# Identity transposes as TensorE's first work, and small moves in the middle of a decoder layer

## The chip, the cores and the metric

The kernel runs on the eight cores of one Trainium2 chip, one batch entry per core, with no traffic between cores. The metric is the device time of the slowest core in microseconds. Engines are named as in the profile: PE (TensorE), DVE (VectorE), ACT (ScalarE), POOL (GpSimd), SP (SyncE, which here issues nearly all transfers).

## What is computed

One decoder layer with three residual steps, for 512 tokens of width 512 per core. Cut to what matters:

```python
x = x + rwkv(layernorm(x))            # K, V, R = mixed tokens @ Wk, Wv, Wr; scan over time; sigmoid(R)*wkv @ Wo
x = x + cross_attention(layernorm(x), ctx)   # 77 context tokens, 16 heads; then relu(o @ W1 + b1) @ W2 + b2
x = x + int8_linear(layernorm(x))     # per-token scale, rounding, product with int8 weights, scale, bias
```

## The kernel before, in words

The kernel is written out by hand in Bass: each engine has one program, in a fixed order, and engines wait on one another through semaphores. Nothing is rescheduled; what stands first on an engine runs first.

The 512 tokens are handled in two halves (`h`) of 256, each made of two groups of 128 tokens. Where the change touches it, the program goes like this.

**The start.** SP issues the loads in one queue: `x` of groups 0 and 1, `columns` (the per-channel vectors), `ctx_wk` (77 context tokens and the key weight side by side, so a row is 77 + 512 values for each of three chunks), the twelve pieces of `w_mix`, the rest of `x`, and then the later weights. DVE normalizes the first two groups, PE transposes them (`mix_transposes(0)`, L281), ACT copies them to `xnT` and DVE and ACT mix neighbouring tokens into `xm`. PE then computes the context keys (`context_keys`, L303, 24 records on TensorE for 12 products in float32) and starts on the units (`project`, L295): a unit is a set of 128 channels of one half, with K, V and R products of eight records each. DVE's first scan (`maxima(0)`, L599) waits for the K and V products of unit 0. Eight units follow one another through PE, DVE, ACT and POOL.

**`keep_clock`** (L272) is a loop of transposes of the 128x128 identity into a bank of PSUM that nobody reads. Its counts are `START_ROUNDS`, `MIX_ROUNDS` and `END_ROUNDS`: ahead of `mix_transposes(0)`, ahead of `context_keys`, and ahead of the last group's quantized transposes. Before, they are 0, 0 and 16. PE's first wait of all is for the identity, which POOL builds (L1215).

**The middle.** For the two halves PE runs: scores of half 0 for group 0 and group 1 (L369 to L371), the context values (`context_values`, L311), `transposes(1)` (L337, the second half's normalized tokens), `queries(1)` (L350 to L352), then `attend(0)` (L382, L391), `hidden(0, ...)` (L417 to L419) with `scores(1, 0)` and `scores(1, 1)` among them, and `mlp` (L455 to L457). For each set of scores DVE takes the maximum per head (`highest`, L682), scales it to `offset` (L686) and subtracts; ACT takes the exponentials. `scores(1, 1)` writes over the banks that hold `scores(1, 0)`, so it waits for DVE to have read them and for ACT's first exponentials of group (1, 0).

DVE splits the second weight of the feed-forward block into a high and a low part (`split_weights`, L653, eight pieces of 128x512) between `split_o(0)` and `highest(1, 0)`. POOL adds the bias `b2` to the four groups of `x` (`add_bias`, L1197) and then makes the low parts of the hidden values (`split_h`, L1188).

**The end.** PE runs the 16 rounds of `keep_clock`, then the transposes of the last group (L469), for which DVE must have rounded that group (L760). DVE scales the product of the third group (L789), then takes the transposed values out of PSUM (L771), PE multiplies (L490), and the last stores leave.

Of the kernel before, what the change touches and what calls it, by code (L numbers as in the profile page):

```python
# [11 lines left out]
F32 = mybir.dt.float32  # L12
# [5 lines left out]
ALU = mybir.AluOpType  # L18
AX = mybir.AxisListType

P = 128
CORES = 8
T, C = 512, 512
M, TD = 77, 384
H = 16
HD = C // H
FF = 2 * C
NC = C // P
NS = T // P
ND = TD // P  # L30
# [3 lines left out]
TT = 256  # L34
SUB = TT // P
LAST = NS - 1
START_ROUNDS, MIX_ROUNDS, END_ROUNDS = 0, 0, 16
COLS = slice(0, C // 2), slice(C // 2, C)
COLUMNS = 7 * NC + NF
HALVES = T // TT  # L40
# [18 lines left out]
K, V, R = range(3)  # L59
# [22 lines left out]
def decoder(nc, a):  # L82
    with ExitStack() as ctx:
# [3 lines left out]
        def sem(name):  # L87
# [5 lines left out]
        columns = sb("columns", [P, COLUMNS])  # L93
# [46 lines left out]
             ("num", [P, TT], F32), ("den", [P, TT], F32)])  # L140
        (ht, h_hi, raw8), (ctx_wk, wv, bv) = overlay(
            nc, ctx, [("ht", [P, H_SLOTS, 2, TT], F32), ("h_hi", [P, NF, TT], F32R), ("raw8", [P, NC, C // 4], I32)],
            [("ctx_wk", [P, ND, M + C], F32), ("wv", [P, ND, C], F32), ("bv", [P, C], F32)])
        (h_lo,), (rw,) = overlay(nc, ctx, [("h_lo", [P, NF, TT], F32R)], [("rw", [P, HALVES, NC, TT], F32)])


# [85 lines left out]
        @block.sync  # L232
        def _(sp):
            for g in range(SUB):
                sp.dma_start(x[:, g], a["x"][g * P:(g + 1) * P, :]).then_inc(x_loaded[g], 16)
            sp.dma_start(columns[:], a["columns"]).then_inc(columns_loaded, 16)
            sp.dma_start(ctx_wk[:], a["ctx_wk"]).then_inc(ctx_loaded, 16)

            for d in range(NC):
                for m in (K, V, R):  # L240
                    sp.dma_start(w_mix[:, d, m], a["w_mix"][d, :, m]).then_inc(mix_loaded[m][d], 16)
                if d == 0:
                    for g in range(SUB, NS):
                        sp.dma_start(x[:, g], a["x"][g * P:(g + 1) * P, :]).then_inc(x_loaded[g], 16)
            sp.dma_start(wo[:], chunks(a["WoT"])).then_inc(wo_loaded, 16)
            sp.dma_start(wq_raw[:], chunks(a["xWq"])).then_inc(wq_loaded, 16)
            sp.dma_start(wv[:], chunks(a["xWv"])).then_inc(wv_loaded, 16)
            sp.dma_start(bv[:], a["bv"].partition_broadcast(P)).then_inc(wv_loaded, 16)
            sp.dma_start(w1_raw[:], chunks(a["xW1"])).then_inc(w1_loaded, 16)
            sp.dma_start(b2[:], a["b2"].partition_broadcast(P)).then_inc(b2_loaded, 16)  # L250

            sp.wait_ge(full[R], UNITS)
            sp.dma_start(w2_raw[:], chunks(a["xW2"])).then_inc(w2_loaded, 16)

            sp.wait_ge(rw_ready, UNITS)
            sp.dma_start(qscale[:], a["q_scale"].partition_broadcast(P)).then_inc(q_loaded, 16)
            sp.dma_start(qbias[:], a["q_bias"].partition_broadcast(P)).then_inc(q_loaded, 16)
            sp.wait_ge(key_full, 1)
            sp.wait_ge(value_ready, 1)
            sp.dma_start(raw8[:], chunks(a["q_wT"])).then_inc(q_loaded, 16)  # L260
            for g, n in ((0, 0), (1, 0), (2, 0), (LAST, 0), (LAST, 1)):
                cols = bank_lin[g][n][1]
                sp.wait_ge(out_ready[g + n], 1)
                sp.dma_start(a["out"][g * P:(g + 1) * P, cols], x[:, g, cols]).then_inc(out_stored, 16)
            sp.wait_ge(out_stored, 16 * len(out_ready))

        @block.tensor
        def _(pe):
# [30 lines left out]
            def context_keys():  # L299
                pe.wait_ge(ctx_loaded, 16)  # L300
                for d in range(NC):
                    for c in range(ND):
                        last = nc.tensor.matmul(bank_r[1][:, d * M:(d + 1) * M], ctx_wk[:, c, M + d * P:M + (d + 1) * P], ctx_wk[:, c, 0:M],  # L303
                                                start=(c == 0), stop=(c == ND - 1))
                last.then_inc(key_full, 1)

# [218 lines left out]
            output(1, 1, range(NC))  # L525
            context_values(range(1))
            scores(0, 1)
            context_values(range(1, ND))
            transposes(1)
            queries(1)  # L530
            attend(0)
            hidden(0, range(2))
# [22 lines left out]
        def _(dve):  # L555
# [121 lines left out]
            def highest(h, s):  # L677
# [3 lines left out]
                view = bank_s[:, :, 0:HM].rearrange("p c (h m) -> p c h m", m=M)  # L681
                nc.vector.tensor_reduce(smax[:, s, :].rearrange("p (c h) -> p c h", c=NC), view, AX.X, ALU.max  # L682
                                        ).then_inc(smax_ready, 1)
                dve.wait_ge(smax_ready, n + 1)
                need(dve, exp_ready, n - SUB + 1)
                nc.vector.tensor_scalar(offset[:, s, :], smax[:, s, :], -SCALE, None, ALU.mult).then_inc(offset_ready, 1)  # L686
# [120 lines left out]
                statistics(0, g)  # L807
            for g in range(SUB):
                normalize(0, g)
            dve.wait_ge(wexp_ready, 1)  # L810
            nc.vector.tensor_scalar(decay[:], wexp[:], -1.0, None, ALU.mult).then_inc(decay_ready, 1)
            nc.vector.tensor_scalar(room[:], bonus[:], -1.0, BONUS_CAP, ALU.mult, ALU.add).then_inc(decay_ready, 1)
            nc.vector.tensor_scalar(tm_less[:], tm[:, 0:R], -1.0, None, ALU.add).then_inc(decay_ready, 1)
            dve.wait_ge(init_ready, 3)
            dve.wait_ge(decay_ready, 3)
            first_difference()
            mix(0, (K, V))
            maxima(0)
            key_gaps(0)
            for g in range(SUB, NS):  # L820
# [24 lines left out]
                    mix(1, (V,))  # L845
            last_result()
            highest(0, 0)
            add_mixed(SUB)
            statistics(1, SUB)
            shift(0, 0)  # L850
# [3 lines left out]
            normalize(1, LAST)  # L854
            highest(0, 1)
            split_x(1)
            shift(0, 1)
            for s in range(SUB):
                invert(0, s)
# [8 lines left out]
            split_weights(w2_raw, w2_hi, w2_lo, w2_hi_ready, 0, w2_ready, range(NF))  # L868
            for s in range(SUB):
                highest(1, s)  # L870
                shift(1, s)
                invert(1, s)
                first_probabilities(1, s)
# [29 lines left out]
        def _(act):  # L903
# [140 lines left out]
            def copy_quantized(g):  # L1044
                act.wait_ge(qt_full, g + 1)
                need(act, lin_full, g - SUB + 1)
                nc.scalar.activation(xqT[:, g % SUB], bank_qt[g % SUB], ACT.Copy).then_inc(qt_copied, 1)

            act.wait_ge(const_ready, 3)
            zeros = zero[:].unsqueeze(2).to_broadcast([P, NC, HM])  # L1050
            nc.scalar.activation(keys_hi[:], zeros, ACT.Copy).then_inc(hi_zeroed, 1)
            nc.scalar.activation(keys_lo[:], zeros, ACT.Copy).then_inc(lo_zeroed, 1)
            act.wait_ge(columns_loaded, 16)
            nc.scalar.activation(wexp[:], decay_log[:], ACT.Exp).then_inc(wexp_ready, 1)
            copy_transposed(0)
            weigh_difference(0)
            copy_keys()
            act.wait_ge(decay_ready, 3)
            for n in range(UNITS):
# [34 lines left out]
        def _(pool):  # L1094
# [131 lines left out]
            for n in range(UNITS):  # L1226
# [6 lines left out]
                if n == 2:  # L1233
                    mix_gate(1)
                if n == 5:
                    split_weights(wq_raw, wq_hi, wq_lo, wq_hi_ready, 0, range(NC), wq_ready)
                    for g in range(SUB):
                        deviations(1, g)
                if n + 1 < UNITS:
                    gaps(n + 1)  # L1240
                numerator(n)
# [10 lines left out]
            probabilities(0, 1)  # L1252
            split_hidden_weights(range(3, 4))
            pool.wait_ge(b2_loaded, 16)
            for g in range(NS):
                add_bias(g, 1, b2, biased)
            split_h(0, range(4))
            probabilities(1, 0)
            probabilities(1, 1)
            for g in range(SUB):  # L1260
# [60 lines left out]
```

## Time and profile before

| what | us |
|---|---|
| median of 3 runs (176.16 to 176.38) | 176.25 |
| the profiled execution, its own time | 175.28 |
| its span, first to last instruction, on the slowest core (core 1) | 173.5 |
| spans of the eight cores | 172.0 to 173.5 |
| PE busy on core 1 | 155.7 (90%) |
| DVE, POOL, ACT busy | 123.1, 103.7, 86.3 |

The span is what the trace shows; 1.78 us lie around it in the profiled execution. Rows are read on core 1 unless they say otherwise. A record of TensorE overlaps the one behind it, so its cost in a row of records is the distance of their starts and not its duration.

### The profile page before, as it was taken

What the parts mean: (1) busy time and instruction counts of PE and PEld (TensorE: products, weight loads), DVE (VectorE), ACT (ScalarE), POOL (GpSimd) and SP (SyncE); (2) the same over time, 40 slices, a digit from 0 to 9 for tenths busy, and PEclk for the clock granted to TensorE, in tenths of its full rate; (3) what the DMA queues carried; (4) which work ended last, traced back from release to release, by engine and by line L of the source; (5) the groups of instructions that cost most, each with busy time, mean ns of one, the idle gap of its engine ahead of it and who ended that gap; (6) DMA issues with size and microseconds to landing.
All of it is one profiled execution on the core that took longest, in us unless ns stands there. A gap on an engine that the chain in (4) does not pass through costs nothing.

```text
span 173.5 us, 2685 instructions; the slowest of 8 cores (172.0 to 173.5 us)
## 1 busy us (share of the span) xinstructions
PE 155.7 (90%) x922; PEld 127.8 (74%) x922; DVE 123.1 (71%) x227; ACT 86.3 (50%) x228; POOL 103.7 (60%) x123
## 2 busy tenths in 40 slices
PE   0469999999999989999979999987999999999890
PEld 0369888887864878965649759987887599889770
DVE  1690189999995799999799849976588180037872
ACT  8154266284872072675455679539604718630120
POOL 1380676989989984867256997603644405281451
PEclk9999999999999999999999999999999999999999
DMA  6899999980000000494000200000000000003003
GB/s 138 197 304 330 337 284 307 278 281 2 0 0 4 0 0 0 135 329 140 4 0 0 62 4 0 2 0 4 0 0 0 0 4 0 0 4 121 0 0 123
DMA packets 7453, 14.72 MB, mean 85 GB/s; under 512 B 656, under 2 KB 1424, under 8 KB 7440
## 3 DMA queue, kind: packets, MB, share of 16 engines
q1 hardware_dynamic: 7440, 14.56, 27.8%
q8 instruction: 7, 0.11, 0.3%
q14 instruction: 6, 0.05, 0.1%
HBM read 13.51 MB, written 1.05 MB: 84 GB/s over the span
## 4 chain that ended last, share of the span: by engine, by line
PE 53%; DVE 25%; issue 8%; ACT 5%; DMA 5%; POOL 1%; SPq 1%; DVEq 0%; POOLq 0%; ACTq 0%
PE bank_s L295 12%; DVE w_lo L653 5%; DMA ctx_wk<-in_ctx_wk 5%; PE bank_r L326 4%; PE bank_r L457 4%; PE bank_r L455 4%; PE bank_r L456 4%; PE bank_r L303 3%; PE bank_s L391 3%; PE bank_s L382 2%; PE bank_m L417 2%; DVE smax L682 2%; PE bank_m L418 2%; PE bank_m L419 2%; DVE sums L619 2%
## 5 line engine op out<-in xcount | busy, mean ns | idle before, releaser
L295 PE MATMUL bank_s<-xm,w_mix 128*128 128x256 f32 x192 | 44.7, 394 | 0.1
L295 PEld LDWEIGHTS bank_s<-xm,w_mix 128*128 128x128 f32 x192 | 37.9, 199 | 6.3 <-issue 0.5
L1188 POOL TENSOR_TENSOR h_lo<-ht,h_hi 128x512 fp32r<-128x512 f32 x8 | 11.0, 1379 | 21.5 <-ACT h_hi L1024 21.4
L1099 POOL TENSOR_TENSOR rstd<-vareps,neghalf 128x1 f32<-128x1 f32 x12 | 7.6, 632 | 18.6 <-DVE vareps L558 15.3
L417 PE MATMUL bank_m<-oT_hi,w_hi 128*128 128x256 f32 x64 | 18.4, 287 | 0.0
L418 PE MATMUL bank_m<-oT_lo,w_hi 128*128 128x256 f32 x64 | 17.9, 280 | 0.0
L419 PE MATMUL bank_m<-oT_hi,w_lo 128*128 128x256 f32 x64 | 17.9, 280 | 0.0
L923 ACT ACTIVATE k<-bank_s 128x256 f32<-128x256 f32 x8 | 3.1, 384 | 25.5 <-DVE eb L605 25.5
L983 ACT ACTIVATE prob<-bank_s,offset 128x77 f32<-128x77 f32 x32 | 9.9, 340 | 8.1 <-DVE offset L686 8.1
L1174 POOL TENSOR_TENSOR w_lo<-w_raw,w_hi 128x512 fp32r<-128x512 f32 x8 | 11.7, 1477 | 2.0 <-ACT w_hi L946 1.3
L417 PEld LDWEIGHTS bank_m<-oT_hi,w_hi 128*128 128x128 f32 x64 | 12.0, 188 | 0.9 <-issue 0.8
L641 DVE RECIPROCAL den<-den 128x256 f32<-128x256 f32 x7 | 12.3, 1753 | 0.2
L418 PEld LDWEIGHTS bank_m<-oT_lo,w_hi 128*128 128x128 f32 x64 | 12.1, 188 | 0.0
L419 PEld LDWEIGHTS bank_m<-oT_hi,w_lo 128*128 128x128 f32 x64 | 12.0, 188 | 0.0
L455 PE MATMUL bank_r<-w_hi,h_hi 128*128 128x512 f32 (+1 forms) x32 | 11.9, 373 | 0.0
L457 PE MATMUL bank_r<-w_lo,h_hi 128*128 128x512 f32 (+1 forms) x32 | 11.8, 367 | 0.0
L456 PE MATMUL bank_r<-w_hi,h_lo 128*128 128x512 f32 (+1 forms) x32 | 11.7, 364 | 0.0
L801 DVE TENSOR_TENSOR x<-x,xn 128x512 f32<-128x512 f32 x2 | 2.3, 1186 | 11.9 <-POOL xn L1210 11.9
L996 ACT ACTIVATE probT<-bank_s 77x512 f32<-77x512 f32 x12 | 6.7, 589 | 8.1 <-PE bank_s L382 8.1
L326 PE MATMUL bank_r<-wo,rw 128*128 128x512 f32 x24 | 10.6, 592 | 0.0
L567 DVE BATCH_NORM_STATS2 stats<-x 128x6 f32<-128x512 f32 x11 | 7.6, 692 | 3.2 <-DMA x<-in_x 2.9
L1179 POOL TENSOR_TENSOR prob<-prob,sinv 128x616 f32<-128x616 f32 x4 | 6.1, 1521 | 6.3 <-DVE sinv L705 6.3
(185 smaller groups left out, 427.3 us busy)
## 6 DMA issues: line engine op xcount, KB each, us to landing
w_raw<-in_xW SPq DMA_DIRECT2D x2, 2048.0 KB, 14.6
w_mix<-in_w_mix SPq DMA_DIRECT2D x12, 256.0 KB, 9.5
x<-in_x SPq DMA_DIRECT2D x4, 256.0 KB, 6.2
wo<-in_WoT SPq DMA_DIRECT2D x1, 1024.0 KB, 12.8
wq_raw<-in_xWq SPq DMA_DIRECT2D x1, 1024.0 KB, 15.1
ctx_wk<-in_ctx_wk SPq DMA_DIRECT2D x1, 883.5 KB, 7.9
wv<-in_xWv SPq DMA_DIRECT2D x1, 768.0 KB, 15.6
out<-x SPq DMA_DIRECT2D x3, 256.0 KB, 2.1
```

The source lines that it names most:

```text
L295: last = nc.tensor.matmul(bank_unit(m, n % 2), w_mix[:, d, m, c, :], xm[:, h, m, c, :], start=(c == 0), stop=(c == NC - 1))
L326: last = nc.tensor.matmul(bank_out[h][s][:], rw[:, h, d, r], wo[:, d, :], start=(d == 0), stop=(d == NC - 1))
L417: nc.tensor.matmul(out, w1_hi[:, c, cols], oT_hi[:, c, :], start=(c == 0), stop=False)
L418: nc.tensor.matmul(out, w1_hi[:, c, cols], oT_lo[:, c, :], start=False, stop=False)
L419: last = nc.tensor.matmul(out, w1_lo[:, c, cols], oT_hi[:, c, :], start=False, stop=(c == NC - 1))
L455: nc.tensor.matmul(bank[:, cols], h_hi[:, e, r], w2_hi[:, e, cols], start=(e == 0), stop=False)
L456: nc.tensor.matmul(bank[:, cols], h_lo[:, e, r], w2_hi[:, e, cols], start=False, stop=False)
L457: last = nc.tensor.matmul(bank[:, cols], h_hi[:, e, r], w2_lo[:, e, cols], start=False, stop=(e == NF - 1))
L641: nc.vector.reciprocal(inverse(n), den[:]).then_inc(inv_ready, 1)
L983: last = nc.scalar.activation(prob[:, s, head], bank_s[:, c, col:col + M], ACT.Exp, scale=SCALE, bias=offset[:, s, head:head + 1], accum_o ...
L1174: nc.gpsimd.tensor_tensor(w1_lo[:, i, cols], w1_raw[:, i, cols], w1_hi[:, i, cols].bitcast(F32), ALU.subtract).then_inc(w1_ready, 1)
L1188: nc.gpsimd.tensor_tensor(h_lo[:, 2 * i:2 * i + 2, :], ht[:, i % H_SLOTS], h_hi[:, 2 * i:2 * i + 2, :].bitcast(F32), ALU.subtract).then_in ...
```

## The change

Three things change together.

1. `keep_clock` runs 22 rounds as PE's first work and 14 rounds between the first token transposes and the key product, and at the end 10 in place of 16.
2. Transfers and the start: `columns` is issued by ACT, as its first instruction, and no longer by SP ahead of `ctx_wk`; the context part of a row of `ctx_wk` is padded from 77 to 80 values; DVE no longer waits for `wexp` before it mixes, and ACT computes `wexp` behind its own part of the mixing.
3. The middle: `transposes(1)` stands ahead of the last two context-value products on PE; `offset` of group (0, 1) is computed on DVE behind `split_x(1)`; POOL splits the last quarter of Wq behind the two `deviations` of the second layernorm; and POOL's `add_bias` for groups 2 and 3 comes between the second and third `split_h`.

```diff
-START_ROUNDS, MIX_ROUNDS, END_ROUNDS = 0, 0, 16
+START_ROUNDS, MIX_ROUNDS, END_ROUNDS = 22, 14, 10
...
-            [("ctx_wk", [P, ND, M + C], F32), ("wv", [P, ND, C], F32), ("bv", [P, C], F32)])
+            [("ctx_wk", [P, ND, MP + C], F32), ("wv", [P, ND, C], F32), ("bv", [P, C], F32)])
...
-            sp.dma_start(columns[:], a["columns"]).then_inc(columns_loaded, 16)
             sp.dma_start(ctx_wk[:], a["ctx_wk"]).then_inc(ctx_loaded, 16)
...
             scores(0, 1)
+            transposes(1)
             context_values(range(1, ND))
-            transposes(1)
...
             highest(0, 1)
             split_x(1)
+            offsets(0, 1)
             shift(0, 1)
...
+            act.dma_start(columns[:], a["columns"]).then_inc(columns_loaded, 16)
             act.wait_ge(const_ready, 3)
...
-                    split_weights(wq_raw, wq_hi, wq_lo, wq_hi_ready, 0, range(NC), wq_ready)
+                    split_weights(wq_raw, wq_hi, wq_lo, wq_hi_ready, 0, range(NC - 1), wq_ready)
                     for g in range(SUB):
                         deviations(1, g)
+                    split_weights(wq_raw, wq_hi, wq_lo, wq_hi_ready, 0, range(NC - 1, NC), wq_ready)
...
-            for g in range(NS):
+            for g in range(SUB):
                 add_bias(g, 1, b2, biased)
-            split_h(0, range(4))
+            split_h(0, range(2))
+            for g in range(SUB, NS):
+                add_bias(g, 1, b2, biased)
+            split_h(0, range(2, 4))
```

On PE, at the very start of its program (a row is an instruction as written, output tile and inputs, and how often it repeats; a float32 product is two records in the trace):

```order
 L267 UNCONDITIONAL_BRANCH
+L272 MATMUL bank_s<-ident 128x128 x22
 L281 MATMUL bank_m<-ident,xn 128x128 x8
+L272 MATMUL bank_s<-ident 128x128 x14
 L303 MATMUL bank_r<-ctx_wk 128x77 x12
 L295 MATMUL bank_s<-xm,w_mix 128x256 x20
```

Two blocks of rounds come in, one ahead of the eight transposes of tokens and one between them and the keys.

On PE, behind the scores of group (0, 1), where the second half's tokens are transposed for the queries:

```order
 L370 MATMUL bank_s<-keys_hi,q_lo 128x308
 L371 MATMUL bank_s<-keys_lo,q_hi 128x308
+L337 MATMUL bank_m<-ident,xn 128x128 x8
 L311 MATMUL bank_r<-wv,ctx_wk 77x512 x2
-L337 MATMUL bank_m<-ident,xn 128x128 x8
 L350 MATMUL bank_m<-xT_hi,wq_hi 128x256
 L351 MATMUL bank_m<-xT_lo,wq_hi 128x256
```

The eight transposes move ahead of the two products of context values.

On POOL, in the stretch of the first half's feed-forward block, before the change:

```order
L1179 TENSOR_TENSOR prob<-prob,sinv 128x616
L1174 TENSOR_TENSOR w_lo<-w_raw,w_hi 128x512 x2
L1197 TENSOR_TENSOR x<-x,b 128x512 x4
L1188 TENSOR_TENSOR h_lo<-ht,h_hi 128x512 x4
L1179 TENSOR_TENSOR prob<-prob,sinv 128x616 x2
```

and with the change, at the same place (line numbers are ten higher):

```order
L1189 TENSOR_TENSOR prob<-prob,sinv 128x616
L1184 TENSOR_TENSOR w_lo<-w_raw,w_hi 128x512 x2
L1207 TENSOR_TENSOR x<-x,b 128x512 x2
L1198 TENSOR_TENSOR h_lo<-ht,h_hi 128x512 x2
L1207 TENSOR_TENSOR x<-x,b 128x512 x2
L1198 TENSOR_TENSOR h_lo<-ht,h_hi 128x512 x2
L1189 TENSOR_TENSOR prob<-prob,sinv 128x616 x2
```

Two of the four bias additions move behind the first two low parts of the hidden values.

## Rows read from the trace of the kernel before

**Rows 1.** Cores: span, mean granted clock of TensorE; the lowest clock of the eight.

```profile
core 3: 172.0 us, clock 0.996
```

**Rows 2.** Stretches: length, busy and records of PE, PEld, DVE, ACT, POOL; clock, DMA share, GB/s.

```profile
26.20:68.90 42.70, 42.10 (x187) 33.64 (x186) 39.00 (x66) 21.38 (x55) 36.42 (x49) 1.00 0.29 88
...
118.10:163.30 45.20, 44.94 (x308) 38.12 (x308) 23.90 (x52) 19.55 (x50) 20.29 (x17) 1.00 0.03 13
```

**Rows 3.** PE records by line: ns least/median/most, first and last start in us.

```profile
L281 PE MATMUL bank_m<-ident,xn x8: 417/421/474, 6.6 to 8.2; 128*128 128x128 f32 x8
...
L303 PE MATMUL bank_r<-ctx_wk x24: 418/418/498, 10.1 to 15.0; 128*128 128x77 f32 x24
...
L295 PE MATMUL bank_s<-xm,w_mix x10: 634/634/717, 15.3 to 19.2; 128*128 128x256 f32 x10
...
L295 PE MATMUL bank_s<-xm,w_mix x27: 379/379/379, 20.2 to 25.8; 128*128 128x256 f32 x27
...
L272 PE MATMUL bank_s<-ident x16: 272/272/273, 165.3 to 167.0; 128*128 128x128 f32 x16
```

**Rows 4.** Chain that ended last, at the start: start, length, what; core 1, then core 6.

```profile
1.64 0.42 SPq L236
...
2.10 7.91 DMA ctx_wk<-in_ctx_wk
...
2.11 8.37 DMA ctx_wk<-in_ctx_wk
```

**Rows 5.** Timeline of the start: start, length, engine, line, operation, tiles; idle before, releaser.

```profile
1.28 0.29 POOL L1215 TENSOR_SCALAR_AFFINE_SELECT ident<-ident 128x128 f32<-128x128 f32 x1 [0.21 <-POOL lneps L1213]
...
17.12 3.53 POOL L1164 TENSOR_TENSOR keys_lo<-keysT,keys_hi 32x308 fp32r<-32x308 f32 x4 [4.07 <-ACT keys_hi L957]
...
21.22 0.69 DVE L599 TENSOR_TENSOR_SCAN pp<-decay,bank_s 128x256 f32<-128x256 f32 x1 [8.25 <-PE bank_s L295]
```

**Rows 6.** Timeline, 86 to 90 us; last, the four `offset` by line (columns as rows 3).

```profile
86.14 1.88 PE L311 MATMUL bank_r<-wv,ctx_wk 128*77 128x512 f32 x4
86.28 0.55 DVE L574 TENSOR_SCALAR xn<-x,mv,rstd 128x512 f32<-128x512 f32 x1 [0.67 <-POOL rstd L1099]
86.74 1.43 DVE L682 TENSOR_REDUCE smax<-bank_s 128x16 f32<-128x1232 f32 x1
...
89.34 1.27 DVE L667 TENSOR_TENSOR xT_lo<-bank_m,xT_hi 128x512 fp32r<-128x512 f32 x2
...
90.08 0.39 PE L350 MATMUL bank_m<-xT_hi,wq_hi 128*128 128x256 f32 x1 [1.18 <-DVE xT_lo L667]
...
L686 DVE TENSOR_SCALAR offset<-smax x4: 178/1093/1218, 80.1 to 121.9; 128x16 f32<-128x16 f32 x4
```

**Rows 7.** Timeline, 102 to 118 us; third, the splits of W2 by line.

```profile
102.00 5.48 POOL L1197 TENSOR_TENSOR x<-x,b 128x512 f32<-128x512 f32 x4
...
104.67 9.16 DVE L653 TENSOR_TENSOR w_lo<-w_raw,w_hi 128x512 fp32r<-128x512 f32 x8
...
L653 DVE TENSOR_TENSOR w_lo<-w_raw,w_hi x8: 675/1162/1780, 104.7 to 113.2; 128x512 fp32r<-128x512 f32 x8
...
109.66 3.02 POOL L1188 TENSOR_TENSOR h_lo<-ht,h_hi 128x512 fp32r<-128x512 f32 x2 [2.19 <-ACT h_hi L1024]
...
110.70 0.30 PE L371 MATMUL bank_s<-keys_lo,q_hi 128*128 128x308 f32 x1
...
113.76 1.42 DVE L682 TENSOR_REDUCE smax<-bank_s 128x16 f32<-128x1232 f32 x1
...
118.14 0.38 PE L369 MATMUL bank_s<-keys_hi,q_hi 128*128 128x308 f32 x1 [1.50 <-ACT prob L983]
```

**Rows 8.** Timeline, 165 to 168 us: the end.

```profile
165.92 0.49 DVE L760 TENSOR_SCALAR prob<-xn,qr 128x512 f32<-128x512 f32 x1
...
166.33 0.74 DVE L789 SCALAR_TENSOR_TENSOR xn<-bank_r,qs,qscale 128x512 f32<-128x512 f32 x1
...
167.51 0.42 DVE L771 TENSOR_SCALAR xqT<-bank_s 128x256 bf16<-128x256 f32 x1 [0.45 <-PE bank_s L469]
```

More of the change, by code:

```diff
@@ L24 @@
 M, TD = 77, 384
+MP = 80
 H = 16
@@ L302, in context_keys @@
                     for c in range(ND):
-                        last = nc.tensor.matmul(bank_r[1][:, d * M:(d + 1) * M], ctx_wk[:, c, M + d * P:M + (d + 1) * P], ctx_wk[:, c, 0:M],
+                        last = nc.tensor.matmul(bank_r[1][:, d * M:(d + 1) * M], ctx_wk[:, c, MP + d * P:MP + (d + 1) * P], ctx_wk[:, c, 0:M],
                                                 start=(c == 0), stop=(c == ND - 1))
@@ L683, in highest, with offsets @@
                                         ).then_inc(smax_ready, 1)
+            def offsets(h, s):
+                n = SUB * h + s
                 dve.wait_ge(smax_ready, n + 1)
@@ L809, in _ @@
                 normalize(0, g)
+            dve.wait_ge(columns_loaded, 16)
+            nc.vector.tensor_scalar(tm_less[:], tm[:, 0:R], -1.0, None, ALU.add).then_inc(decay_ready, 1)
+            dve.wait_ge(init_ready, 3)
+            first_difference()
+            dve.wait_ge(decay_ready, 1)
+            mix(0, (K, V))
             dve.wait_ge(wexp_ready, 1)
@@ L812, in _ @@
             nc.vector.tensor_scalar(room[:], bonus[:], -1.0, BONUS_CAP, ALU.mult, ALU.add).then_inc(decay_ready, 1)
-            nc.vector.tensor_scalar(tm_less[:], tm[:, 0:R], -1.0, None, ALU.add).then_inc(decay_ready, 1)
-            dve.wait_ge(init_ready, 3)
             dve.wait_ge(decay_ready, 3)
-            first_difference()
-            mix(0, (K, V))
             maxima(0)
@@ L847, in _ @@
             highest(0, 0)
+            offsets(0, 0)
             add_mixed(SUB)
@@ L870, in _ @@
                 highest(1, s)
+                offsets(1, s)
                 shift(1, s)
@@ L1052, in _ @@
             nc.scalar.activation(keys_lo[:], zeros, ACT.Copy).then_inc(lo_zeroed, 1)
+            copy_transposed(0)
             act.wait_ge(columns_loaded, 16)
+            weigh_difference(0)
             nc.scalar.activation(wexp[:], decay_log[:], ACT.Exp).then_inc(wexp_ready, 1)
-            copy_transposed(0)
-            weigh_difference(0)
             copy_keys()
@@ L1312 @@
     cores = [shared | {"in_x": np.ascontiguousarray(given["x"][b]), "in_ctx_wk": np.ascontiguousarray(
-        np.concatenate([inner(given["ctx_768"][b].T), inner(given["L0_xattn_Wk"])], axis=2))} for b in range(CORES)]
+        np.concatenate([inner(np.pad(given["ctx_768"][b].T, ((0, 0), (0, MP - M)))), inner(given["L0_xattn_Wk"])],
+                       axis=2))} for b in range(CORES)]
     nc = bacc.Bacc("TRN2", target_bir_lowering=False)
```

## The prediction

> **What bounds the kernel now.** I read the cores first: on no core is the mean granted clock below 0.996 [rows 1], so nothing throttles the array once it has its full clock. The stretches come next: from 26 to 69 us PE is busy for 42.10 of 42.70 us, and from 118 to 163 us for 44.94 of 45.20 [rows 2]. The kernel is a queue of TensorE work, and what takes time off PE's queue ahead of 26 us, or out of its few waits behind it, should move the end by as much. The clock column reads 1.00 in every stretch, but the records themselves say when the array was slow. The reader should look at the distances of starts, line by line. A product of 256 columns takes (19.2 - 15.3) / 9 = 0.43 us early and (25.8 - 20.2) / 26 = 0.215 us later: the array ran at the lower of its two levels (1.2 GHz) until about 19.6 us and at the upper (2.4 GHz) from there. The keys ahead of them take (15.0 - 10.1) / 23 = 0.213 us each at the lower level. A transpose of 128x128 takes 0.23 us there ((8.2 - 6.6) / 7, with a short wait inside) and (167.0 - 165.3) / 15 = 0.113 us at the upper level [rows 3]. PE was busy without a break from 10.05 us, first with keys, and the level rose some 4.3 us behind the first product.
>
> The chain of waits names what starts this: SP issues `ctx_wk` at 2.10 us, it lands 7.91 us later at 10.01, and on core 6 at 10.48, the latest landing of the eight [rows 4]. DVE sat idle for 8.25 us until the first scan at 21.22 [rows 5], so its mixing was long done. Then I looked for PE's waits. Two matter: 1.18 us ahead of the second half's queries [rows 6] and 1.50 us ahead of the scores of (1, 1) [rows 7]. Last comes the tail [rows 8].
>
> **The start.** The identity is ready at 1.57 us [rows 5]. 22 rounds at the lower level take 22 x 0.213 = 4.7 us, to about 6.3 us, and PE's first token transpose waits for its tokens until 6.6 [rows 3]: the rounds are hidden in idle time. No row shows whether transposes alone bring the upper level. Products brought it 4.3 us after the first of them, and the 22 rounds keep PE busy for 4.7; I take it that the level rises at the end of the rounds or in the token transposes behind them. Those then end near 8.0, 14 rounds cost 14 x 0.113 = 1.6 us, PE is free at 9.6, and the wait for `ctx_wk` covers them. If the weights landed at 9.5, that cover would be gone and the rounds would cost 0.1.
>
> From the landing on, the 24 key records take 24 x 0.113 = 2.7 us in place of 5.2 (I take for them the price of the transpose, as the two cost the same at the lower level), and the 16 records of K and V take 16 x 0.215 = 3.4 us in place of the 5.8 from 15.3 until just ahead of the scan. With keys at 10.05 the first scan starts near 10.05 + 2.7 + 3.4 + 0.17 = 16.3 instead of 21.22: 4.9 us. Core 6 would be 0.47 us later; the columns' issue, which holds `ctx_wk` back by 2.10 - 1.64 = 0.46 us in SP's queue [rows 4], is gone for all cores, and I let the two cancel. The bounds are 4.4 (no landing moves) and 5.4 (core 1's landing gains all of it). What the padding does to the transfer no row shows; I give it nothing.
>
> What could eat the 4.9? On POOL the four parts of `split_keys` last from 17.12 to 20.65 [rows 5], until 5.2 us behind the end of the keys, and POOL's first `ea` is queued behind them. They would now end near 17.9, while the scan ends at 17.0: `ea` is 0.9 us late. DVE uses it behind the second scan, one unit (24 x 0.215 = 5.2 us) later, so this is absorbed. DVE now waits for `columns` itself ahead of the mixing, but ACT issues them at once and nothing asks for them before the tokens are transposed; the issue (0.42 us) delays ACT's zero fills, for which only the key split waits. From unit 0 on all engines follow PE, so the whole 4.9 us moves to the end.
>
> **The middle.** Two of its edits reach PE. First, `transposes(1)`. PE begins the value products at 86.14, right behind the scores of (0, 1), and the tokens are normalized only at 86.83 [rows 6]. PE now waits 0.7 us there, with the value products and the queries queued behind; it transposes until 87.7 and does the value products (1.88 us with their tail, some 1.7 without) until 89.45. DVE, which sat on `offset` for up to 1.22 us, now splits first: the maximum ends at 88.17, `xT_lo` takes 0.64 each, and the first is there at 88.8. So the queries start at 89.45 instead of 90.08: 0.6 us. The upper bound is 0.9, if the value products are faster at that place. The lower is nothing: `offset` of (0, 1) comes 0.25 us later than before, and its exponentials stand ahead of the transposes of probabilities.
>
> Second, POOL's bias additions. Four of them run from 102.00 to 107.48, just when DVE splits W2 from 104.67 to 113.83. DVE's eight pieces take 0.68 us at best and 1.78 at worst, and the long ones are those beside POOL's work [rows 7]. Behind the last piece stands the maximum of (1, 0) at 113.76, then `offset`, ACT's exponentials, and PE's wait of 1.50 us, which ends at 118.14. With two additions moved, POOL is idle from 104.7 until the first hidden values near 109, and DVE's pieces, at 0.68 each, are done near 110. The maximum then waits for the scores themselves, which PE finishes at 111.0: 2.7 us sooner than 113.76. Of this a late `offset` beside POOL's moved additions takes back up to 1.0 (1.22 against 0.18 us [rows 6]). 1.7 is more than the wait of 1.50, so I take 1.4; the bounds are 0 and 1.5. The third low part on POOL, now behind the moved additions, was due only behind the exponentials.
>
> The split of Wq and the order of `wexp` cost nothing: DVE normalizes only behind a scan that PE feeds, and POOL's `ea` waits for the same scan.
>
> **The end.** Ten rounds instead of 16 free PE at 165.3 + 1.1 = 166.4, as the rounding ends (166.41). DVE, busy with the third group's product until 167.07, takes the transposes at 167.1 instead of 167.51 [rows 8]: 0.4 us, between 0 and 0.6.
>
> **The sum.** 4.9 + 0.6 + 1.4 + 0.4 = 7.3 us. The profiled execution, with a span of 173.5, took 175.28; it would take 168.0. The median of the runs is 176.25, which is 0.97 above it, and this is the scale that will be measured: 169.0.
>
> **The rivals.**
>
> *Transposes don't raise the clock.* The rounds then run at the lower level: the 22 stay hidden, but 14 x 0.213 = 3.0 us from 8.4 on end at 11.4, and the keys start 1.35 us late and slow. If the level rises when it does now, half of that comes back (0.7 us lost); if the rise moves along, 1.35 is lost; I take 1.0. The other parts still give 2.4: 176.25 + 1.0 - 2.4 = 174.85. For it: neither the eight token transposes from 6.6 us nor PE's 5.2 us of keys brought the upper level [rows 3]. Against it: eight are few, and the keys are another kind of work. Chance 0.17.
> The Trainium skill speaks for this rival: "TensorE: Matmul & The Clock Gate", Part 4, says that transposes do not engage the full clock the way products do. By that rule the time would be this rival's 174.85; the trace has no long stretch of transposes at the lower level that would decide it.
>
> *The level rises, but late on one core.* If it comes only during the 14 rounds, these cost up to 3.0 us instead of 1.6 and the keys start up to 1.35 us late, though fast: 169.0 + 1.4 = 170.4. The slowest of eight cores sets the time, so one suffices. Chance 0.10.
>
> *The middle gives nothing.* POOL's work is only moved, and DVE may meet it elsewhere: 169.0 + 2.0 = 171.0. Chance 0.12.
>
> *The clock falls again.* Eight cores are dense for longer. If the array goes back to the lower level for a while later on, each microsecond of work in that stretch costs one more (0.43 against 0.215). From 7.3 us of such work on the gain is gone; with 10 us the time is 176.25 + 2.7 = 178.95. Against it: a mean of 0.996 at the least, with PE as busy from 26 us on as it will be [rows 1, 2]. Chance 0.05.
>
> **How the numbers follow.** The forecast has 0.56. The late rise, the idle middle and most of the first rival (0.12 of 0.17) are faster too: 0.56 + 0.10 + 0.12 + 0.12 = 0.90. Of the first rival 0.03 ends within 0.2%, which is about what a measurement of this kernel can tell from no change, and 0.02 above it; with the falling clock, slower is 0.07. The upper bounds add to 5.4 + 0.9 + 1.5 + 0.6 = 8.4, or 167.8; I go to 167.4 for the transfer, whose gain no row bounds. Up to 172.2 lie the late rise and the idle middle, both at their bounds; these two and the forecast hold 0.78, and a corner of the first rival the rest.
>
> **What would show it.** In the changed profile: rounds from about 1.6 us at 0.21 us apart and later at 0.11; key records 0.11 apart from the first; products of unit 0 at 0.215 and a first scan near 16.3. If the keys still stand 0.21 apart and begin past 11, the first rival is true. The queries of half 1 should wait under 0.3 us behind the value products, the scores of (1, 1) hardly at all, and the W2 splits should mostly take 0.68 us. If PE is idle for more than a microsecond in all in the units, what I let POOL absorb was not absorbed, and I am wrong there.

## The result and the profile after

| what | before | after |
|---|---|---|
| median, us | 176.20 (4 runs, 175.01 to 176.38) | 169.53 (4 runs, 169.21 to 170.24) |
| ratio to the runs of before | | 0.9664, interval 0.9624 to 0.9704 |
| profiled execution; span of its slowest core | 175.28; 173.5 (core 1) | 169.21; 167.4 (core 6) |
| first scan (L599), mean of the eight cores and range | 20.46 (19.80 to 21.22) | 16.20 (15.84 to 16.84) |
| from the first scan to the end of the last product (L490), mean | 147.78 | 145.66 |
| from there to the end of the span, mean and range | 4.46 (4.36 to 4.57) | 5.15 (4.47 to 5.78) |

The kernel is faster, by 5.9 us by the ratio. Medians and ratios here and below leave out slow executions, those in which the cores of one die took over 1% longer at a lower granted clock: three of run 2's six (172.60 to 173.73 us) and one of run 12's six (190.57 us). The last three rows split the execution into three stretches that add up on each core, and they are the measure in every experiment below: a start that is 4.26 us shorter, a middle 2.12 shorter, and a tail 0.69 longer. The prediction had 4.9 for the first, 2.4 for the second, and no word on the third.

First the start, on the timeline of PE on the slowest core after the change (start, length, engine, line, tiles, count; in brackets the idle time ahead and who ended it):

```profile
1.63 4.95 PE L272 MATMUL bank_s<-ident 128*128 128x128 f32 x22 [1.63 <-POOL ident L1225]
6.54 1.69 PE L281 MATMUL bank_m<-ident,xn 128*128 128x128 f32 x8
8.07 1.69 PE L272 MATMUL bank_s<-ident 128*128 128x128 f32 x14
9.60 2.80 PE L303 MATMUL bank_r<-ctx_wk 128*128 128x77 f32 x24
12.23 8.84 PE L295 MATMUL bank_s<-xm,w_mix 128*128 128x256 f32 x40
```

A row's length holds the last record whole, so the distance of starts is (4.95 - 0.47) / 21 = 0.213 us in the 22 rounds, the lower level, and (1.69 - 0.27) / 13 = 0.109 in the 14, the upper one. The keys stand (2.80 - 0.28) / 23 = 0.11 us apart from the first, where [rows 3] had 0.213, and the products of unit 0 (8.84 - 0.38) / 39 = 0.217. No idle time stands ahead of the keys here: `ctx_wk` had landed at 9.15 us and the keys waited for the end of the 14 rounds, 0.45 us. It is the same on cores 2 and 4 (0.7 and 0.6 us); on the other five PE waits for the landing. On core 7 the rise falls within the 22 rounds:

```profile
1.63 4.08 PE L272 MATMUL bank_s<-ident 128*128 128x128 f32 x22 [1.63 <-POOL ident L1225]
```

4.08 us for 22 is too little for 0.213 each and too much for 0.109: it fits some 15 at the lower level, to about 4.7 us. By the records of clock and starts the granted clock rises at 4.66 to 6.23 us on five cores, within the 22 rounds, and at 7.62 to 7.71, in the transposes of tokens, on three. Before the change it rose at 16.97 to 19.85. The first scan follows at 16.00 on core 6:

```profile
16.00 0.69 DVE L599 TENSOR_TENSOR_SCAN pp<-decay,bank_s 128x256 f32<-128x256 f32 x1 [3.02 <-PE bank_s L295]
```

Then the stretch of units that [rows 2] shows, moved with the scan (columns as there):

```profile
21.00:63.70 42.70, 41.49 (x184) 33.09 (x183) 39.07 (x64) 21.14 (x54) 35.93 (x49) 1.00 0.39 119
```

PE is idle for 1.21 us, where it was 0.60. All of what is new stands ahead of one group of records, the transposes of half 0. The timeline of PE, DVE and POOL there:

```profile
57.92 1.09 PE L337 MATMUL bank_r<-ident,xn 128*128 128x128 f32 x8 [1.14 <-DVE xn L574]
...
56.22 1.65 DVE L574 TENSOR_SCALAR xn<-x,mv,rstd 128x512 f32<-128x512 f32 x2
...
54.94 1.27 POOL L1165 TENSOR_TENSOR wq_lo<-wq_raw,wq_hi 128x512 fp32r<-128x512 f32 x1
56.16 0.62 POOL L1134 TENSOR_TENSOR ea<-pp 128x256 f32<-128x256 f32 x1
56.95 0.64 POOL L1137 TENSOR_TENSOR e<-k,pp 128x256 f32<-128x256 f32 x1 [0.17 <-ACT k L932]
```

The fourth low part of Wq holds POOL until 56.2, its `ea` and `e` then run beside DVE's two normalizations, and these take 1.65 us together; the same wait of PE was 0.54 before. The rest of the middle came out as forecast. These rows answer to [rows 6]: the wait has moved from the queries to the transposes and halved.

```profile
82.24 1.09 PE L337 MATMUL bank_m<-ident,xn 128*128 128x128 f32 x8 [0.58 <-DVE xn L574]
83.17 1.02 PE L311 MATMUL bank_r<-wv,ctx_wk 128*77 128x512 f32 x2
...
83.62 1.29 DVE L667 TENSOR_TENSOR xT_lo<-bank_m,xT_hi 128x512 fp32r<-128x512 f32 x2
84.83 0.17 DVE L690 TENSOR_SCALAR offset<-smax 128x16 f32<-128x16 f32 x1
```

And these to [rows 7]: every split of W2 takes 0.69 us (the first row is the line's summary: least, median and most ns), the maximum waits for PE's scores and not for DVE's own queue, and the scores of (1, 1) wait for nothing.

```profile
L653 DVE TENSOR_TENSOR w_lo<-w_raw,w_hi x8: 681/686/689, 99.4 to 103.7; 128x512 fp32r<-128x512 f32 x8
...
105.86 1.44 DVE L682 TENSOR_REDUCE smax<-bank_s 128x16 f32<-128x1232 f32 x1 [1.51 <-PE bank_s L371]
107.33 1.09 DVE L690 TENSOR_SCALAR offset<-smax 128x16 f32<-128x16 f32 x1
...
111.29 0.30 PE L369 MATMUL bank_s<-keys_hi,q_hi 128*128 128x308 f32 x1
```

Of [rows 8], DVE now takes the transposed values right behind the third group's product, with no wait:

```profile
159.47 0.74 DVE L793 SCALAR_TENSOR_TENSOR xn<-bank_r,qs,qscale 128x512 f32<-128x512 f32 x1
...
160.13 0.41 DVE L775 TENSOR_SCALAR xqT<-bank_s 128x256 bf16<-128x256 f32 x1
```

Last the tail. The summary of the stores on core 6 says how many us lie between issue and landing (least, median, most):

```profile
DMA to landing us min/median/max: 2.1/2.3/3.8
```

The 3.8 are the last store's. The view of the DMA queues from 163.0 to 167.5 us (packets, MB, share of 16 engines' time) has beside the stores' own packets one of instructions, and 2.9% of 16 x 4.5 us is 2.1 us for this packet alone, from 163.9 to 166.0 us:

```profile
q14 instruction: 1, 0.01, 2.9%
```

All but 18 packets of the last store are done by 164.7 us. These 18 start one behind another only when the packet of instructions has ended. This is the queue of the stores from 164.8 to 167.4 us:

```profile
q1 hardware_dynamic: 18, 0.02, 1.8%
```

The same two views of before, on core 1 and from 170.2 to 173.5 us, are these: 2.5 us at most, and 0.7% of 16 x 3.3, or 0.4 us, for the packet.

```profile
DMA to landing us min/median/max: 2.0/2.1/2.5
```

```profile
q14 instruction: 1, 0.01, 0.7%
```

### The profile page after: what moved, and what is told of

The parts are those of the page before. It is cut to its first block, busy times and chain, and to the rows that moved or that the text cites. A ratio compares the mean times of both kernels' runs of the same rounds, so it can differ in the third digit from the quotient of the medians.

```text
span 167.4 us, 2745 instructions; the slowest of 8 cores (166.3 to 167.4 us)
## 1 busy us (share of the span) xinstructions
PE 155.9 (93%) x950; PEld 129.0 (77%) x952; DVE 119.0 (71%) x227; ACT 86.2 (51%) x228; POOL 102.7 (61%) x123
## 3 DMA queue, kind: packets, MB, share of 16 engines
HBM read 13.51 MB, written 1.05 MB: 87 GB/s over the span
## 4 chain that ended last, share of the span: by engine, by line
PE 65%; DVE 19%; issue 9%; POOL 3%; ACT 1%; DVEq 0%; POOLq 0%; ACTq 0%
PE bank_s L295 12%; PE bank_m L417 5%; PE bank_m L418 5%; PE bank_m L419 5%; PE bank_r L326 4%; PE bank_r L455 4%; PE bank_r L456 4%; PE bank_s L272 4%; PE bank_r L457 4%; PE bank_s L382 3%; PE bank_s L391 3%; DVE sums L619 2%; DVE pp L599 2%; DVE den L627 2%; PE bank_r L303 2%
## 5 line engine op out<-in xcount | busy, mean ns | idle before, releaser
L295 PE MATMUL bank_s<-xm,w_mix 128*128 128x256 f32 x192 | 42.4, 380 | 0.1
L295 PEld LDWEIGHTS bank_s<-xm,w_mix 128*128 128x128 f32 x192 | 36.2, 190 | 5.7 <-issue 0.5
L1184 POOL TENSOR_TENSOR w_lo<-w_raw,w_hi 128x512 fp32r<-128x512 f32 x8 | 10.6, 1352 | 1.9 <-ACT w_hi L955 1.2
L1028 ACT ACTIVATE ht<-bank_m,columns 128x256 f32<-128x256 f32 x16 | 6.7, 471 | 6.1 <-PE bank_m L419 6.1
## 6 DMA issues: line engine op xcount, KB each, us to landing
wq_raw<-in_xWq SPq DMA_DIRECT2D x1, 1024.0 KB, 16.3
```

What stands on the lines that cost most here:

```text
L295: last = nc.tensor.matmul(bank_unit(m, n % 2), w_mix[:, d, m, c, :], xm[:, h, m, c, :], start=(c == 0), stop=(c == NC - 1))
L1184: nc.gpsimd.tensor_tensor(w1_lo[:, i, cols], w1_raw[:, i, cols], w1_hi[:, i, cols].bitcast(F32), ALU.subtract).then_inc(w1_ready, 1)
```

## The experiments

All have the kernel before beside them on the same chip. "Scan", "stretch" and "tail" are the three measures of the table above, means of eight cores unless a core is named.

| run | median us | ratio to before (interval) | scan | stretch | tail |
|---|---|---|---|---|---|
| changed kernel | 169.53 | 0.9664 (0.9624 to 0.9704) | 16.20 | 145.66 | 5.15 |
| 1, no rounds at the start | 173.91 | 0.9912 (0.9888 to 0.9935) | 20.16 | 145.69 | 5.03 |
| 2, the 22 alone | 172.71 | 0.9822 (0.9788 to 0.9856) | 17.99 | 145.66 | 4.39 |
| 3, the 14 alone | 170.99 | 0.9744 (0.9725 to 0.9763) | 18.05 | 145.66 | 4.73 |
| 4, rounds alone, in the kernel before | 171.15 | 0.9758 (0.9738 to 0.9778) | 16.10 | 147.86 | 4.44 |
| 5, Wq in one piece | 169.53 | 0.9642 (0.9608 to 0.9676) | 16.00 | 145.10 | 5.28 |
| 6, bias additions back | 170.85 | 0.9722 (0.9696 to 0.9749) | 16.22 | 146.91 | 4.91 |
| 7, transposes back | 170.25 | 0.9681 (0.9655 to 0.9707) | 16.24 | 146.28 | 5.27 |
| 8, all engines wait for the store | 168.36 | 0.9596 (0.9561 to 0.9631) | 16.19 | 145.71 | 4.22 |
| 9, 5 and 8 together | 167.82 | 0.9579 (0.9557 to 0.9602) | 16.32 | 145.09 | 4.25 |
| 10, 5 and DVE's wait alone | 169.18 | 0.9659 (0.9638 to 0.9680) | 16.25 | 145.15 | 5.27 |
| 11, changed kernel again | 169.86 | 0.9695 (0.9667 to 0.9724) | 16.11 | 145.64 | 5.11 |
| 12, 16 rounds at the end | 169.27 | 0.9683 (0.9654 to 0.9711) | 16.24 | 146.22 | 4.81 |

**1. No rounds at the start.**

```diff
-START_ROUNDS, MIX_ROUNDS, END_ROUNDS = 22, 14, 10
+START_ROUNDS, MIX_ROUNDS, END_ROUNDS = 0, 0, 10
```

> The changed kernel without the 22 and the 14 rounds (START_ROUNDS and MIX_ROUNDS at 0, END_ROUNDS at 10). Theory A, the rounds bring the upper level early: without them the keys stand 0.21 us apart again, the level rises at 15 to 20 us, the first scan starts near 21 us instead of 15.8 to 16.8, and the time is about 4.4 to 5.2 us above the changed kernel's 169.5: 174 to 175 us. Theory B, the earlier columns, the padding or DVE's new order moved the start: the first scan stays below 18 us and the time below 171.5 us. Either way the units' waits (transposes of half 0 at 1.1 us, scores of (1, 1) with none) should be those of the changed kernel.

Theory A. The keys on the slowest core (7) stand (5.40 - 0.42) / 23 = 0.217 us apart again, and its first scan is at 21.08:

```profile
9.72 5.40 PE L303 MATMUL bank_r<-ctx_wk 128*128 128x77 f32 x24 [1.20 <-DMA ctx_wk<-in_ctx_wk]
```

The stretch stays at 145.69, so the rounds touch nothing but the start: they are worth 0.9912 - 0.9664 of 176.2, or 4.4 us.

**2. The 22 without the 14.** (22, 0, 10.)

> The changed kernel with the 22 rounds and without the 14. Theory A, the 22 rounds and the token transposes behind them are enough, and the level once risen stays: the keys begin when the context weights land (9 to 10.3 us), 0.11 us apart, and the time is that of the changed kernel, 169.5 us within 0.3. Theory B, in the pause between the token transposes (done near 8) and the landing the array falls back: the keys or the products behind them run at 0.21 or 0.43 us on at least one core, and the time is 171 to 174.5 us, as the slowest core sets it. Theory C, on the cores where the level rose only at 7.6 us in the changed kernel it needs more work to rise: the same time as B, but the records of those cores never show the upper level ahead of the keys.

Theory B, on five of the eight cores. The timeline of PE on core 3:

```profile
1.63 4.67 PE L272 MATMUL bank_s<-ident 128*128 128x128 f32 x22 [1.63 <-POOL ident L1225]
...
9.62 5.40 PE L303 MATMUL bank_r<-ctx_wk 128*128 128x77 f32 x24 [1.72 <-DMA ctx_wk<-in_ctx_wk]
```

Its stretches, with the columns of [rows 2] (the granted clock is the third value from the right):

```profile
9.30:19.50 10.20, 9.88 (x35) 8.98 (x36) 3.35 (x10) 4.55 (x13) 5.62 (x9) 0.50 1.00 324
19.60:24.00 4.40, 4.40 (x22) 3.88 (x21) 2.92 (x9) 1.80 (x5) 2.48 (x4) 1.00 0.99 296
```

Its level had risen at 5.9 us: the transposes of tokens run 0.11 us apart. Behind them PE stands still for 1.72 us until the weights land, and from 9.3 to 19.5 us the granted clock is 0.50. Its first scan is at 20.91, no better than without any rounds. The level fell likewise on cores 0, 4, 6 and 7. On these five cores the pause ahead of the keys is 0.56 to 1.96 us; on cores 0 and 6 the level fell only behind it, among the keys. It did not fall on cores 1, 2 and 5, with pauses of 0.71 to 1.14. The row of core 1 for comparison:

```profile
9.45 2.90 PE L303 MATMUL bank_r<-ctx_wk 128*128 128x77 f32 x24 [0.71 <-DMA ctx_wk<-in_ctx_wk]
```

What decides between these cores stays open. It is not the length of this pause alone, as core 0 lost the level behind 0.56 us and core 2 kept it over 1.14, and it is not the core: in the fastest execution, 171.47 us, the cores with the lowest mean clock (0.975 to 0.983) are 2, 6 and 7. What follows is that the 14 rounds earn 172.71 - 169.53 = 3.2 us by the medians and 2.8 by the ratios, though they mostly fill a wait: they hold the level over it. On all eight cores of the changed kernel, and in the traces of runs 4 to 12, which have both blocks too, the granted clock, once risen, does not fall before the last product has ended.

**3. The 14 without the 22.** (0, 14, 10.)

> The changed kernel with the 14 rounds and without the 22. Theory A, any continuous run of transposes raises the level: eight token transposes and 14 rounds from 6.3 us take 22 x 0.213 = 4.7 us, to 11.0, the level rises at their end or just behind, the keys start at 11 instead of 9.3 to 10.3 and are fast: 170.2 to 171 us. Theory B, the rise needs work from early on, or products: the keys start at 11 at 0.21 us, the first scan comes near 21 us, and the time is 174 to 176 us.

Theory A. On the slowest core (1) the 14 rounds run at the lower level and the keys begin at 12.04, mostly fast:

```profile
9.05 3.19 PE L272 MATMUL bank_s<-ident 128*128 128x128 f32 x14
12.04 3.06 PE L303 MATMUL bank_r<-ctx_wk 128*128 128x77 f32 x24
```

The level rises at 10.4 to 13.0 us, on four cores ahead of the first key and on four within the first 1.1 us of the keys. The 22 early rounds are worth the remaining 1.5 us.

**4. The rounds alone**, in the kernel before: (22, 14, 16) and nothing else of the change.

> The kernel before with 22 and 14 rounds and nothing else changed (END_ROUNDS stays 16). Theory A, the start is worth 4.4 to 5.2 us and needs only the rounds: 176.2 - 4.8 = 171.4 us, and the middle and the end (the scores of (1, 1) wait 1.5 us again, the second half's queries 1.2) cost the 2.5 us that then are missing against the changed kernel, less the 0.6 us that its transposes of half 0 lose: 171.4 us against 169.5. Theory B, the earlier columns and the padding carry a part of the start: the first scan is above 17.3 us on the slowest core, and the time above 172 us.

Theory A: 171.15 us, a ratio of 0.9758. The scan is at 16.10, as with the whole change, so the earlier `columns` and the padded rows give nothing here. The rest of the change is worth 1.7 us by the ratios (0.0094 of 176) and 1.4 by the three measures: a stretch 2.20 shorter, a tail 0.71 longer. The waits of the middle are back, on the slowest core (5):

```profile
85.68 0.39 PE L350 MATMUL bank_m<-xT_hi,wq_hi 128*128 128x256 f32 x1 [1.18 <-DVE xT_lo L667]
...
113.77 0.38 PE L369 MATMUL bank_s<-keys_hi,q_hi 128*128 128x308 f32 x1 [1.53 <-ACT prob L983]
```

**5. Wq's low part in one piece.**

```diff
-split_weights(wq_raw, wq_hi, wq_lo, wq_hi_ready, 0, range(NC - 1), wq_ready)
+split_weights(wq_raw, wq_hi, wq_lo, wq_hi_ready, 0, range(NC), wq_ready)
 for g in range(SUB):
     deviations(1, g)
-split_weights(wq_raw, wq_hi, wq_lo, wq_hi_ready, 0, range(NC - 1, NC), wq_ready)
```

> The changed kernel with POOL's low part of Wq in one piece again, all four parts ahead of the deviations. Theory A, the fourth part behind the deviations (54.94 to 56.16 us on core 6) pushes POOL's ea and e onto DVE's normalization, which PE's transposes of half 0 wait for: with it put back that wait falls from 1.13 to 0.54 us, the stretch from the first scan to the last product is 0.6 us shorter (145.1 instead of 145.7), and the time is 169.5 - 0.6 = 168.9 us. Theory B, the longer wait comes from the order of the whole start (units that run 5 us earlier meet other DMA and POOL work): it stays at 1.13 us and the time at 169.5 us.

Theory A in the trace. On its slowest core (4) the normalizations take 1.05 us together instead of 1.65, and PE waits half as long:

```profile
57.53 1.09 PE L337 MATMUL bank_r<-ident,xn 128*128 128x128 f32 x8 [0.54 <-DVE xn L574]
...
56.42 1.05 DVE L574 TENSOR_SCALAR xn<-x,mv,rstd 128x512 f32<-128x512 f32 x2
```

The stretch is 0.56 us shorter on the mean, but the median did not follow: 169.53 us again (0.4 us less by the ratios, whose intervals overlap). The tail, 4.7 to 5.8 us by core, can hide that much. With a tail that is the same on all cores, in run 9, the gain comes nearer to showing.

**6. The bias additions back**, all four ahead of `split_h(0, range(4))`.

> The changed kernel with POOL's four bias additions together again ahead of split_h(0). Theory A, they lengthen DVE's splits of W2 (0.69 us each now, up to 1.8 beside them) and so hold back the maximum of (1, 0): PE's wait ahead of the scores of (1, 1), now none, is 1.4 to 1.5 us again, and the time is 170.9 to 171.0 us. Theory B, the wait went because of DVE's offsets and transposes(1) earlier in the program: no wait above 0.3 us, time 169.5 us.

Theory A, somewhat smaller than expected in the wait: 1.0 to 1.1 us instead of 1.4 to 1.5. The splits of W2 on its slowest core (4), and PE's wait:

```profile
L653 DVE TENSOR_TENSOR w_lo<-w_raw,w_hi x8: 678/935/1808, 100.2 to 107.2; 128x512 fp32r<-128x512 f32 x8
...
113.29 0.38 PE L369 MATMUL bank_s<-keys_hi,q_hi 128*128 128x308 f32 x1 [1.10 <-ACT prob L992]
```

The stretch is 1.25 us longer, which is what moving the two additions is worth. The other 0.4 of the old wait went with the rest of the change. That fits POOL's rows: its additions run from 97.11 to 102.58 here and overlap the splits, from 100.22, by 2.4 us, where in [rows 7] it was 107.48 - 104.67 = 2.8.

**7. The transposes back** behind the value products, and `offset` of (0, 1) ahead of `split_x(1)`.

> The changed kernel with transposes(1) behind the value products again and offset of (0, 1) ahead of split_x(1). Theory A, PE waits 1.18 us for xT_lo ahead of the second half's queries instead of 0.58 us ahead of the transposes: 0.6 us more from the first scan to the last product (146.3), time 170.1 us. Theory B, the split of x is not what PE waits for any more and the order is worth nothing: 169.5 us.

Theory A: PE waits 1.19 us at L350 on its slowest core, the stretch is 0.62 us longer. The time, 170.25 us, is near theory A's, but its interval overlaps those of the changed kernel; the stretch tells it, the time alone would not.

**8. All engines wait for the last store.**

```diff
 linear(LAST)
+pe.wait_ge(out_stored, 16 * len(out_ready))
...
 finish(LAST, 1)
+dve.wait_ge(out_stored, 16 * len(out_ready))
...
 square_last()
+act.wait_ge(out_stored, 16 * len(out_ready))
...
+pool.wait_ge(out_stored, 16 * len(out_ready))
```

> The changed kernel, in which TensorE, VectorE, ScalarE and GpSimd also wait for the last store at the end of their programs, as SyncE does. In the trace of the changed kernel one packet of 8192 bytes of instructions is fetched between the last two stores and takes 0.6 to 2.1 us by core, and on all eight cores the last store's packets end 0.69 us behind that packet's end. Theory A, the fetch belongs to an engine that has come to the end of its program and holds back the last store: with the waits it is gone from that place, the last store lands 2.0 to 2.5 us after its issue instead of 2.5 to 3.8, and the span is 0.5 to 1.3 us shorter; if the fetch then has to follow the landing, as much as 0.5 us of that is lost again: 168.3 to 169.2 us. Theory B, the last store is slow for another reason (all cores store at about the same moment): its landing stays at 2.5 to 3.8 us and the time at 169.5 us or above.

Theory A. No packet of instructions is left between issue and landing, and the stores on its slowest core (4) land like this:

```profile
DMA to landing us min/median/max: 1.7/2.0/2.3
```

The last one takes 1.8 to 1.9 us on every core instead of 2.5 to 3.8. The tail is 4.19 to 4.27 us on all eight; from landing to the end it is now 0.8 us, where it was 0.4, so about 0.4 is paid back. The time is 168.36 us, 0.0068 below the changed kernel's ratio, 1.2 us.

**9. Runs 5 and 8 together.**

> The changed kernel with Wq's low part in one piece and the four waits for the last store, that is the last edits of the fifth and the eighth run together. Theory A, the 0.55 us that the first gained in the units was hidden by the slow last store, and the two add: first scan to last product 145.1 us, last product to the end 4.2 us on all cores, time 168.4 - 0.55 = 167.8 us. Theory B, what ends sooner only waits longer at the end: the tail grows by what the units gain and the time stays at 168.4 us.

Theory A: 167.82 us, with a stretch that is 0.62 shorter than run 8's and a tail that stays. The time is 0.54 below run 8 by the medians and 0.3 by the ratios; as the two intervals overlap, it is the stretch that shows the gain. This version beats both kernels: its interval (0.9557 to 0.9602) lies below that of the changed kernel beside it in run 11 (0.9667 to 0.9724). Its slowest span is 166.3 us, on core 4, and the stores there land like this:

```profile
DMA to landing us min/median/max: 1.7/2.1/2.2
```

**10. Run 5 with DVE's wait alone.**

> The same, but VectorE alone waits for the last store; TensorE, ScalarE and GpSimd end their programs as in the changed kernel. Theory A, the instruction packet between the stores is fetched for VectorE, whose last instruction ends just ahead of it: the last store lands 1.9 us after its issue as with four waits, and as fewer engines are released behind the landing the 0.8 us from landing to end shrink towards the 0.4 of the changed kernel: 167.4 to 167.8 us. Theory B, it is another engine's: the packet is still there, the landing takes 2.5 to 3.8 us, and the time is that of the fifth run, 169.5 us.

Theory B: the packet is still there on the slowest core (2), 2.0% of 16 x 4.1 us or 1.3 us, and the last store takes 3.6 us. VectorE's wait alone does not move the fetch; which of the other three engines it belongs to was not tried. The queue's row, from 163.2 to 167.3 us, and the stores:

```profile
q14 instruction: 1, 0.01, 2.0%
```

```profile
DMA to landing us min/median/max: 2.0/2.2/3.6
```

**11. The changed kernel again.**

> The changed kernel itself once more, beside the others: 169.5 us, ratio 0.966 to the kernel before, last store 2.5 us and more behind its issue on most cores.

169.86 us; the two measurements of the changed kernel differ by 0.3%, which is the size below which the times here tell nothing and the stretches must.

**12. Sixteen rounds at the end.** (22, 14, 16.)

> The changed kernel with 16 rounds ahead of the last transposes instead of 10. Theory A, six rounds of 0.11 us delay the last transposes and all behind them: first scan to last product 146.05 to 146.2 instead of 145.66 us, time 169.9 to 170.1 us. Theory B, the rounds are hidden by DVE's rounding: the stretch stays at 145.7 us, the time at 169.5 us. Theory C, the later end only lets the last store out of the other cores' way: the stretch is longer, the tail shorter, and the time 169.5 us.

Theory C. The stretch is 0.56 us longer, so the six rounds do lie on PE's path. But the tail is 0.3 us shorter, and the time, 169.27 us, is that of the changed kernel within the scatter.

## Why the prediction came out where it did, step by step

**The rounds raise the clock: right.** Runs 1, 3 and 4 show it from three sides, and where it happens, at the end of the rounds or among the tokens, is where it was expected. The first rival falls. With it falls, for this kernel, the rule cited from the Trainium skill ("TensorE: Matmul & The Clock Gate", Part 4) that transposes do not engage the full clock: 22 transposes and at most eight more brought the upper level at 4.66 to 7.71 us on all eight cores. The measurement decides.

**The start's size: 4.9 forecast, 4.26 measured on the mean** (4.38 from the slowest scan to the slowest scan). The first scan "near 16.3" was right for the mean, 16.20. What was too large is the distance to it: the 4.9 is counted on core 1, which of all cores of the kernel before took longest from the first key to the scan, 11.17 us against 10.61 on the mean. The new way takes 6.47 us on the mean, where 6.27 was forecast. From the slowest scan to the slowest scan, the step that failed is the one that let the later landing of one core and the earlier issue of `columns` cancel. `ctx_wk` is now issued 0.47 us earlier, but it lands at 8.98 to 10.29 us, where it was 8.89 to 10.48, and on the mean at 9.49 as in run 4, without that edit, at 9.48; the scan of run 4 is the same too. On the latest core (3) the keys start at 10.33 and the scan at 16.84. So the lower bound, "no landing moves", was the likely one.

**The 14 rounds: nearly right in their cost, missed in their use.** The wait covers them on five cores. On cores 2, 4 and 6 the weights landed at 8.98 to 9.15 us, ahead of the end of the rounds, and the keys start 0.4 to 0.7 us late; the prediction had named this case and put it at 0.1, with a landing at 9.5. The core with the latest scan (3) is not among them. The prediction gave the falling clock a rival of its own, but for later stretches; run 2 shows that the pause ahead of the keys is the place, and that these rounds are worth 2.8 to 3.2 of the start's 4.4 us.

**POOL absorbs what comes late: wrong by the test that the prediction set.** PE is idle for 1.21 us in the units, more than a microsecond. The late `ea` of unit 0 is absorbed as said. The step that failed is "The split of Wq and the order of `wexp` cost nothing": it asked when DVE's normalization is fed, and not what POOL would do beside it. The moved quarter of Wq cost 0.56 us (run 5).

**The transposes of half 1: right,** 0.6 forecast and 0.62 measured (run 7); PE's wait there was put at 0.7 and is 0.58.

**The bias additions: right in mechanism and nearly in size,** 1.4 forecast, 1.25 measured (run 6). The splits of W2 went to 0.69 us, the maximum came to wait for the scores, and the late `offset`, 1.09 us, was the price the prediction had named.

**The end: right on PE, of no use in the time.** 0.4 forecast, 0.56 measured in the stretch (run 12), and lost behind it in the tail.

**The tail: missed.** No step of the prediction looked past the last product. 0.69 us of the gain on the mean, and 1.3 on core 6 (5.78 against 4.46 on core 1 of before), went into a slower last store. That the fetched packet of instructions holds it back is shown by run 8, where the fetch is gone and the delay with it on all eight cores, and by the 18 packets of the store that wait for its end. The Trainium skill ("DMA: Bandwidth & Descriptors", Queues, rings and completion order) says that a DMA engine takes turns between its queues by whole packets. The trace agrees: on every core of the changed kernel the store's last packets end 0.69 us behind the end of that one packet. Why the packet takes longer after the change is not settled. On the mean it took 0.61 to 0.64 us in the kernels whose cores end their products 1.5 to 5.3 us apart, each counted from its own start (before, runs 2 and 4), and 1.2 to 1.5 where they end within 0.4 to 0.9 (changed kernel, runs 5, 7, 10 and 11). That fits eight cores that store at the same moment. But runs 1, 3, 6 and 12 lie between in the packet (0.8 to 1.1 us) with cores 0.8 to 1.6 apart, so their spreads overlap with both groups, and no run set the spread by itself.

**The sum.** In the three stretches the gain is 4.26 + 2.12 - 0.69 = 5.69 us, against 7.3 forecast: 0.6 missing in the start, 0.3 in the middle (0.56 lost at Wq, 0.3 gained elsewhere), 0.7 in the tail. The median, 169.53 against 169.0, looks closer than that: by the medians the gain is 6.7 us and by the ratio 5.9, and the runs of each kernel scatter by about 1 us, so a part of this closeness is luck.

## What to carry to other kernels

Rounds of work that nobody reads can be worth microseconds in two places: as the first work, to bring TensorE's clock up, and in a pause, to keep it up; without the second the first may be lost on some cores, and the slowest core sets the time. When work is moved on an engine off the critical path, ask not only who waits for it but what will now run beside it: here a quarter of a weight's split, moved on GpSimd, put two of its small instructions beside VectorE's normalizations, which grew from 1.05 to 1.65 us and cost 0.56. And follow the forecast past the last product: look for what the DMA engines fetch while the last store leaves, and judge small edits by their own stretch, as the end can hide half a microsecond either way.

## What the runs showed of the hardware that was not expected

- Transposes of the identity raise the granted clock by themselves, on five cores within the 22 rounds; in run 1 the tokens' transposes and the keys did not, on any core.
- The granted clock fell from 1.0 to 0.5 on five of eight cores behind pauses of 0.56 to 1.96 us that followed 30 transposes, and came back only 3.4 to 10.2 us later, among the keys or the products (run 2). On the three others it held over pauses of 0.71 to 1.14 us.
- One 8 KB packet of instructions, fetched while the last store leaves, took 0.3 to 2.2 us by core and kernel, and the last store landed 2.2 to 3.9 us behind its issue, where it takes 1.8 to 1.9 in run 8; with the fetch out of the way the end was 0.9 us sooner on the mean (tail 4.22 against 5.15).
